# Attention and routed experts on one core: the marks of the routing made by VectorE, four chunks at a time, and the first gathers moved

**Profiler page.** How to read it: one execution, slowest core, us unless ns; L and a number is a source line. 1 busy time by engine, 2 the same in 40 slices (tenths; PEclk the granted TensorE clock), 3 DMA queues, 4 the chain that set the end, 5 groups by cost and what they waited for, 6 DMA issues and landing times.

```text
span 467.6 us, 14514 instructions
## 1 busy us (share of the span) xinstructions
PE 423.6 (91%) x4698; PEld 384.3 (82%) x4698; DVE 376.8 (81%) x1021; ACT 332.9 (71%) x844; POOL 291.5 (62%) x467
## 2 busy tenths in 40 slices
PE   7999899999998998965697479999999999999993
PEld 4988788988897887844687379999999999999993
DVE  2978999999999999895599537878878787778863
ACT  1558889999988888853675437777777777777770
POOL 2033677677776779987759966665666665664332
PEclk9999999999999999997898769999999999999998
DMA  8625355555565454112410011321212222200000
GB/s 287 239 91 187 107 160 158 164 177 177 175 207 176 140 169 137 46 57 69 146 38 13 23 57 51 100 70 54 69 50 66 64 63 66 68 25 27 20 18 2
DMA packets 23448, 46.91 MB, mean 100 GB/s; under 512 B 4683, under 2 KB 17228, under 8 KB 21200
## 3 DMA queue, kind: packets, MB, share of 16 engines
q1 hardware_dynamic: 17424, 31.82, 20.9%
q0 software_dynamic: 4992, 12.60, 8.8%
q10 hardware_dynamic: 960, 1.57, 1.0%
HBM read 35.22 MB, written 13.50 MB: 104 GB/s over the span
## 4 chain that ended last, share of the span: by engine, by line
PE 44%; DVE 30%; POOL 12%; issue 8%; DMA 2%; ACT 2%; DVEq 1%; POOLq 1%; ACTq 0%
PE ps_o L1832 18%; PE ps_qk L1806 10%; PE ps_va L1806 10%; DVE w L1072 4%; POOL wqk_b L523 4%; DVE arena L1283 3%; DVE arena L1276 2%; POOL arena L523 2%; DVE st L1286 2%; DMA w<-in_wmod 2%; DVE arena L1312 2%; DVE arena L971 2%; DVE logits L1297 2%; DVE arena L1268 1%; DVE st L884 1%
## 5 line engine op out<-in xcount | busy, mean ns | idle before, releaser
L1832 PE MATMUL ps_o<-w,arena 128*128 x912 | 106.6, 273 | 0.0
L1832 PEld LDWEIGHTS ps_o<-w,arena 128*128 128x128 f16 x912 | 87.8, 98 | 10.3 <-issue 0.5
L810 ACT ACTIVATE arena<-ps_qk,arena 128x128 f32<-128x128 f32 x156 | 44.5, 368 | 61.5 <-PE ps_qk L1806 58.7
L1417 DVE COPY w<-w 128x2048 f16 x78 | 60.3, 775 | 32.8 <-PE ps_qk L1806 26.1
L660 POOL DMA_INDIRECT out_rows<-arena,slot_token x39 | 46.4, 1190 | 33.8 <-POOL arena L654 29.8
L1403 DVE TENSOR_TENSOR arena<-arena 128x512 f16<-128x512 f32 x78 | 55.0, 705 | 9.6 <-ACT arena L818 9.5
L1806 PE MATMUL ps_qk<-arena,w 128*128 128x128 f16 x936 | 61.8, 225 | 0.9 <-issue 0.9
L1806 PE MATMUL ps_va<-arena,w 128*128 128x128 f16 x936 | 60.6, 223 | 2.0 <-DVE w L1417 2.0
L1806 PEld LDWEIGHTS ps_qk<-arena,w 128*128 128x128 f16 x936 | 58.5, 101 | 2.8 <-issue 1.9
L1806 PEld LDWEIGHTS ps_va<-arena,w 128*128 128x128 f16 x936 | 57.2, 100 | 2.7 <-DVE w L1417 2.2
L654 POOL TENSOR_TENSOR arena<-arena 128x256 f32<-128x256 f32 x38 | 27.5, 723 | 48.8 <-DVE arena L1509 48.8
(11 more groups left out here) (268 smaller groups left out, 883.4 us busy)
## 6 DMA issues: line engine op xcount, KB each, us to landing
w<-in_w_raw SPq DMA_DIRECT2D x16, 1024.0 KB, 5.5
token_rows<-arena SPq DMA_DIRECT2D x64, 128.0 KB, 2.7
arena<-in_x SPq DMA_DIRECT2D x32, 128.0 KB, 2.2
b_sb<-in_b2b SPq DMA_DIRECT2D x1, 1024.0 KB, 5.7
w<-in_wmod ACTq DMA_DIRECT2D x1, 768.0 KB, 8.4
w<-in_wqkv SPq DMA_DIRECT2D x1, 768.0 KB, 8.1
arena<-token_rows,slot_token POOLq DMA_INDIRECT x39, 3.5
out_rows<-arena,slot_token POOLq DMA_INDIRECT x39, 2.6
```

The source lines that it names most:

```text
L810: last = act.activation(hid[:, f, :], bank[("qk", "va")[h]][:, (f % 4) * P:(f % 4 + 1) * P], ACT.Relu, bias=consts_now[:, r, f:f + 1], sca ...
L1417: dve.tensor_copy(now[:, :, i * F // 2:(i + 1) * F // 2], of[:, :, i * F // 2:(i + 1) * F // 2]).then_inc(s_w1, 1)
L1832: last = pe.matmul(bank[f"o{n % 2}"][:, 0:D], hid_parts[:, r % 2, b, f, :], w[:, bass.ds(m, 1), a, f * D:(f + 1) * D].rearrange("p a d -> ...
```

**Old kernel.**

| | before |
|---|---|
| time, median of 3 runs (lowest to highest) | 469.73 us (469.01 to 469.81) |
| the profiled execution: time, span | 469.46 us, 467.6 us |
| busy: TensorE, VectorE, ScalarE, GpSimd | 423.6, 376.8, 332.9, 291.5 us |
| chain that ended last, by engine | TensorE 44%, VectorE 30%, GpSimd 12% |
| GpSimd's late marks (L523), 24 | 0.61 us each (median), from 248.0 to 271.3 us |
| GpSimd's early marks (L523), 16 | 0.60 us each (median), from 180.9 to 199.9 us |
| the chain of waits in 246 to 272 us | GpSimd: marks, 8 at a time (6.84, 6.99 and 4.67 us), and its other work between them |

**Task.**

```
h = layernorm(x) * (1 + ca) + sa
q, k, v = relu(h @ Wq.T + bq), relu(h @ Wk.T + bk), h @ Wv.T + bv
# per token t:  s = gamma*s + outer(k_t, v_t);  z = gamma*z + k_t
#               y_t = (q_t @ s) / (q_t . z + 1e-6)
x = x + ga * y
h = layernorm(x) * (1 + cb) + sb
e = argmax(h @ Wr.T + br)                       # one of 8 experts per token
x = x + gb * (relu(h @ W1[e].T + b1[e]) @ W2[e].T + b2[e])
```

**Patch.**

- Marks: VectorE makes them, four chunks in one comparison (128 x 512), the early ones in steps 28 and 29, 24 late ones behind tiles 2, 3 and 4, two operations a tile. The slot numbers are kept as halves for it. The tiles' matrix numbers are worked out behind tile 4 instead of tile 2.
- Places: GpSimd does the multiplications, an addition and a subtraction of the early places, and multiplies the early tile columns by the codes; it keeps the multiplication of the late ones. Factors of 128 are folded into earlier operations.
- Order: the early choice starts a step sooner; TensorE takes the early list's products in step 30, not 31, and the list is read in step 31, not 32.
- Gathers: GpSimd gathers tiles 0 and 1 in step 31, tile 2 in step 33 before it sets the constants of four tiles instead of two, and tile 3 in step 34, behind that step's inverse deviations.
- TensorE's filler matmuls before the first tile are 8 and 8 instead of 4 and 6.

```diff
+        s_limit, s_early, s_removed = map(sem, ("early_limits_ready", "early_step", "early_tokens_removed"))
...
-        slot_a, tile_a16 = before_a[:, 80:80 + NA], before_a[:, 96:96 + NA // 2].bitcast(F16)
+        slot_a, tile_a16 = (before_a[:, i:i + NA // 2].bitcast(F16) for i in (80, 96))
...
-            def mark_slots(of, numbers, i):
-
-                for n in range(i * MARKS, (i + 1) * MARKS):
-                    last = pool.tensor_scalar(of[:, n, :], slot_no16, numbers[:, n:n + 1], None, ALU.is_equal)
-                last.then_inc(s_bits, 1)
+            def early_places(s):
+
+                if s == NA + 9:
+                    pool.wait_ge(s_limit, 1)
+                    pool.tensor_tensor(of_experts(upto_a), of_experts(upto_a), chosen_a, ALU.mult).then_inc(s_early, 1)
+                    pool.tensor_tensor(of_experts(place_a), of_experts(place_a), by_expert(firstc_a, NA),
+                                       ALU.add).then_inc(s_early, 1)
+                if s == NA + 10:
+                    pool.wait_ge(s_early, 2)
+                    pool.tensor_tensor(place_a, place_a, upto_a, ALU.mult).then_inc(s_early, 1)
+                    pool.tensor_tensor(chosen_a, chosen_a, of_experts(upto_a), ALU.subtract).then_inc(s_removed, 1)
+                if s == NA + 13:
+                    pool.wait_ge(s_hot, 1)
+                    pool.tensor_tensor(in_tile_a, in_tile_a, code16[:, 0:NA].unsqueeze(2).to_broadcast([P, NA, TA]),
+                                       ALU.mult).then_inc(s_numbers, 1)
 
...
+            def third_gather():
+
+                pool.wait_ge(s_x1, NCH - 1)
+                gather(2)
+
+            def fourth_gather():
+
+                pool.wait_ge(s_x1, NCH)
+                gather(3)
 
...
-                constants_of(0)
-                constants_of(1)
+                for n in range(4):
+                    constants_of(n)
...
+                    if k == NCH // B + 1:
+                        fourth_gather()
...
-                if 0 <= (i := 2 * k + u - (NCH - MARKS)) < MARKS:
-                    pool.wait_ge(s_minus, 1)
-                    mark_slots(in_slot_a, slot_a, i)
+                early_places(B * k + u)
...
+                if (k, u) == (NCH // B - 1, 1):
+                    first_gathers()
                 if (k, u) == (NCH // B, 1):
-                    first_gathers()
+                    third_gather()
                     tile_constants()
 
             slots(pool, *ATT, slot)
 
-            pool.wait_ge(s_x1, NCH)
-            for n in range(2, 4):
-                gather(n)
-                constants_of(n)
...
-                if TA - 6 <= s < TA - 3:
-                    i = s - TA + 6
-                    if i == 0:
-                        pool.wait_ge(s_minus, 2)
-                        pool.wait_ge(s_hot, 2)
-                        pool.tensor_tensor(in_tile, in_tile, code16.unsqueeze(2).to_broadcast([P, NCH, TB]),
-                                           ALU.mult).then_inc(s_numbers, 1)
-                    mark_slots(in_slot, slot_f, 2 * i)
-                    mark_slots(in_slot, slot_f, 2 * i + 1)
+                if s == TA - 5:
+                    pool.wait_ge(s_hot, 2)
+                    pool.tensor_tensor(in_tile, in_tile, code16.unsqueeze(2).to_broadcast([P, NCH, TB]),
+                                       ALU.mult).then_inc(s_numbers, 1)
...
+            def mark_slots(of, numbers, i):
+
+                these = slice(i * MARKS, (i + 1) * MARKS)
+                dve.tensor_tensor(of[:, these, :], slot_no16.unsqueeze(1).to_broadcast([P, MARKS, P]),
+                                  numbers[:, these].unsqueeze(2).to_broadcast([P, MARKS, P]),
+                                  ALU.is_equal).then_inc(s_bits, 1)
 
             def early_route_1(s):
-
-                level()
-                if s == NA + 5:
-                    mark(choose(8, NA, 0))
-                    mark(dve.memset(within_a, 1.0))
-                if s == NA + 6:
-                    mark(choose(8, NA, 3))
-                if s == NA + 7:
-                    mark(dve.tensor_copy(count_a.bitcast(I32), upto_a[:, NA - 1:NE * NA:NA]))
-                if s == NA + 8:
-                    mark(dve.tensor_tensor_scan(end_a, con("ones")[:, 0:1].to_broadcast([P, NE]), full_a, 1.0,
-                                                ALU.mult, ALU.add))
-                if s == NA + 9:
-                    mark(dve.tensor_tensor(take_a, endc_a, firstc_a, ALU.subtract))
-                if s == NA + 10:
-                    mark(dve.scalar_tensor_tensor(of_experts(place_a), by_expert(firstc_a, NA), float(P),
-                                                  of_experts(place_a), ALU.mult, ALU.add))
-                if s == NA + 11:
-                    mark(dve.tensor_copy(pos_ai.bitcast(I32), pos_a))
-                    mark(dve.tensor_tensor(chosen_a, chosen_a, of_experts(upto_a), ALU.subtract))
-                if s == NA + 12:
-                    mark(dve.tensor_tensor(in_tile_a, tile_a16.unsqueeze(2).to_broadcast([P, NA, TA]),
-                                           tile_no16[:, 1:TA + 1].unsqueeze(1).to_broadcast([P, NA, TA]),
-                                           ALU.is_equal))
-                if s == NA + 13:
-                    mark(dve.tensor_reduce(tile_af, late_a, AX_X, ALU.add))
-
-            def early_route_2(s):
 
                 level()
                 if s == NA + 5:
                     mark(choose(8, NA, 1))
-                    mark(dve.memset(within_a[:, 0:NE * NA:NA], 0.0))
+                    mark(dve.memset(within_a, 1.0))
                 if s == NA + 6:
                     choose(8, NA, 4).then_inc(s_chosen, 1)
                 if s == NA + 7:
+                    hop(dve.tensor_copy(count_a.bitcast(I32), upto_a[:, NA - 1:NE * NA:NA]))
                     mark(dve.tensor_scalar(full_ai.bitcast(I32), count_a.bitcast(I32), 7, None, ALU.arith_shift_right))
                 if s == NA + 8:
-                    mark(dve.tensor_scalar(endc_a, end_a, float(TA + 1), None, ALU.min))
-                    mark(dve.tensor_tensor(first_a, end_a, full_a, ALU.subtract))
-                if s == NA + 9:
-                    mark(dve.scalar_tensor_tensor(of_experts(upto_a), by_expert(take_a, NA), float(P),
-                                                  of_experts(place_a), ALU.mult, ALU.is_gt))
-                if s == NA + 10:
-                    mark(dve.tensor_tensor(place_a, place_a, upto_a, ALU.mult))
+                    hop(dve.tensor_scalar(firstc_a, first_a, float(TA + 1), float(P), ALU.min, ALU.mult))
+                    mark(dve.tensor_tensor(take_a, endc_a, firstc_a, ALU.subtract))
                 if s == NA + 11:
-                    mark(dve.tensor_scalar(tile_ai.bitcast(I32), pos_ai.bitcast(I32), 7, None, ALU.arith_shift_right))
-                    mark(dve.tensor_scalar(slot_ai.bitcast(I32), pos_ai.bitcast(I32), P - 1, None, ALU.bitwise_and))
+                    dve.wait_ge(s_early, 3)
+                    mark(dve.tensor_reduce(pos_a, place_a.rearrange("p (e n) -> p n e", e=NE), AX_X, ALU.add))
                 if s == NA + 12:
-                    dve.tensor_tensor(in_tile_a, in_tile_a, code16[:, 0:NA].unsqueeze(2).to_broadcast([P, NA, TA]),
-                                      ALU.mult).then_inc(s_hot, 1)
+                    mark(dve.tensor_copy(slot_a, slot_ai.bitcast(I32)))
+                    mark(dve.tensor_copy(tile_a16, tile_ai.bitcast(I32)))
                 if s == NA + 13:
-                    mark(dve.tensor_scalar(tile_matrix[:, 0:TA], tile_af, 2.0, None, ALU.mult))
-
-            def early_route_3(s):
+                    mark_slots(in_slot_a, slot_a, 1)
+                if s == NA + 14:
+                    mark(dve.tensor_reduce(tile_af, late_a, AX_X, ALU.add))
+                if s == NA + 15:
+                    early_tokens()
+
+            def early_route_2(s):
 
                 level()
                 if s == NA + 5:
                     mark(choose(8, NA, 2))
+                    mark(dve.memset(within_a[:, 0:NE * NA:NA], 0.0))
+                if s == NA + 7:
+                    hop(dve.tensor_copy(full_a, full_ai.bitcast(I32)))
+                    mark(dve.tensor_tensor_scan(end_a, con("ones")[:, 0:1].to_broadcast([P, NE]), full_a, 1.0,
+                                                ALU.mult, ALU.add))
+                if s == NA + 8:
+                    dve.tensor_tensor(of_experts(upto_a), by_expert(take_a, NA), of_experts(place_a),
+                                      ALU.is_gt).then_inc(s_limit, 1)
+                if s == NA + 11:
+                    mark(dve.tensor_copy(pos_ai.bitcast(I32), pos_a))
+                if s == NA + 12:
+                    dve.tensor_tensor(in_tile_a, tile_a16.unsqueeze(2).to_broadcast([P, NA, TA]),
+                                      tile_no16[:, 1:TA + 1].unsqueeze(1).to_broadcast([P, NA, TA]),
```

(118 more changed lines are left out.)

**Estimate beforehand.** The prediction took the expert stage behind its start as bound by TensorE, which loses time to waits around the change. Its sum: 469.7 - 10.5 (late marks) - 7 (gathers), attention about 0, = 452.2 us; range 445 to 461.

**Effect.** The edit saved 1.4% of the run time.

| | before | after |
|---|---|---|
| time, median (lowest to highest) | 469.37 us (468.21 to 469.81), 4 runs | 462.76 us (461.84 to 463.54), 4 runs |
| ratio, 95% interval | | 0.9862 (0.9832 to 0.9892) |
| the profiled execution: time, span | 469.46, 467.6 us | 461.84, 459.7 us |
| busy: TensorE, VectorE, ScalarE, GpSimd | 423.6, 376.8, 332.9, 291.5 us | 423.1, 382.4, 333.0, 266.8 us |
| chain that ended last, by engine | TensorE 44%, VectorE 30%, GpSimd 12% | TensorE 75%, VectorE 12%, GpSimd 3% |

A forecast was written before the change was run, and what follows sets the result against it.

The forecast's parts named there:

- 10.5 us from the late marks: From 240 to 290 us: late marks on VectorE, about 0.65 us an operation, give back 10.5 of 16.5 us lost.
- TensorE has to wait about 2 us: Behind tile 4: the last two late mark operations follow its end, so TensorE waits about 2 us for them.
- Of the 11.8 us I give back 7: Between the stages: earlier gathers cut 7 us from TensorE's 11.8 us wait for the first two gathered tiles.
- The attention: about 0: From 180 to 200 us: four marks bring VectorE 2.6 us, five small operations leave it; net about 0.
- The way to a slower kernel: In attention and tiles, VectorE's comparison takes 2.4 us an operation, ten cost 24 us: about 476 us; chance 0.04.

**Why the prediction was partly wrong.**

The forecast was 452 us (445 to 461): 10.5 us from the late marks, 7 us from the gathers, 0 in the attention. The time was 462.76 us against 469.37. The direction was right, clear of the noise; but with a margin of 2% for "faster" the two kernels count as the same, which had been given a chance of 0.02.

- **The main cause of what was won: GpSimd no longer holds TensorE with the late marks.** The forecast named this wait (9.8 us, with a low clock behind it) as the largest term, and that was right: it fell to 4.6 us. Moving the late marks alone to VectorE in the old kernel gave 463.6 us, 5.9 us under it, and putting them back on GpSimd in the new kernel gave 468.1 us, 5.4 us over it.
- **Its size was wrong: 10.5 us forecast, about 6 measured.** The step that failed is "TensorE has to wait about 2 us" behind tile 4. It waits 4.6 us, since the last two mark operations stand in VectorE's stream behind 4.1 us of other work for tiles 4 to 7, two weight copies among it, and after a stretch from 240 to 260 us in which VectorE is busy 19.05 of 20 us. That is 2.6 us of the shortfall. The late marks took a median of 0.95 us, not 0.65, and tile 6's first matmuls, behind the wait, run at a granted clock of 0.50, the 1.2 GHz level (2.56 instead of 1.34 us). With three mark operations behind tile 2 and three behind tile 3, none behind tile 4, the wait was gone and the kernel took 459.6 us, although tile 5 then started later.
- **"Of the 11.8 us I give back 7" failed.** The wait for gathered rows went to nothing, but the whole front of the change (all but the late marks) is worth 1.35 us: with it and the old late marks the kernel took 468.1 us beside 469.5 us. The forecast named VectorE's weight pieces, logits and choice as what would hold the first tiles next; it missed that the last logits wait for the last norms on GpSimd. In both kernels gathers and constants stand in front of these norms: 6.2 us of them before, 6.4 us after, since two more tiles' constants took the place of one gather. With the attention 2.5 us later the logits came at 220.3 us instead of 217.7. VectorE idled 4.3 us for them (1.3 us before), and TensorE waited 2.0 us for the choice and 2.6 us for tile 1's weights behind it. Putting the norms first brought tile 1 3.8 us sooner but made TensorE wait 3.0 us for tile 3's rows, and only 1.1 us remained, within the intervals. Leaving GpSimd's constants out (and with them the experts' scale and bias) gave 458.9 us, 3.8 us less. So between the stages GpSimd's serial work, more than the gather's place in it, is a limit of about that size.
- **"The attention: about 0" failed**, by 2.5 us. The reading was that four marks of 0.65 us replace small operations on VectorE. But VectorE was already busy 18.02 of 20 us there, and the small operations that left it did not pay for the marks: chunk 30 is projected 1.5 us and chunk 31 2.5 us later. Making three of the four early mark operations twice, 0.68 to 1.21 us each, moved chunk 31 by another 2.0 us, net of what was late before them, so these steps pass VectorE's work on almost one to one. How much of the 2.5 us the small operations gave back, and whether the new order of the routing adds to it, was not tried apart.
- **The way to a slower kernel**, a comparison at 2.4 us an operation, did not occur: the quickest took 0.68 us, the slowest 1.22 us.

How the front's gain splits among earlier gathers, the start of the routing a step sooner and the fillers was not tried. Nor were any two of the better orders tried together.

**What to carry to other kernels.**

A wait that vanishes is worth no more than the distance to the next one: list what else the waiting engine needs at that point, and follow each back through its engine's own stream, above all on an engine that also issues the transfers. When work is moved to another engine, its place in that stream counts as much as its length: the last part of it must not stand behind the event that its reader has just passed. On an engine that is 90% busy, count added work at its full length: here three more operations of 0.68 to 1.21 us delayed the stage by 2.0 us.

**What the hardware showed that was not expected.**

A VectorE operation was held for about the whole length of a GpSimd operation beside it. In the changed kernel GpSimd multiplies the tile columns in 1.79 us, and one VectorE operation, 0.47 us elsewhere, takes 2.47 us beside it. VectorE's timeline, then GpSimd's:

```profile
251.44 2.47 DVE L1447 SCALAR_TENSOR_TENSOR arena<-mod_rows_sb,slot_late,arena 128x256 f32<-128x256 f32 x1
...
259.30 0.47 DVE L1447 SCALAR_TENSOR_TENSOR arena<-mod_rows_sb,slot_late,arena 128x256 f32<-128x256 f32 x1
```

```profile
251.83 1.79 POOL L667 TENSOR_TENSOR mod_rows_sb<-mod_rows_sb,c 128x960 f16<-128x960 f16 x1
```

The longer operation ends just behind GpSimd's, at 253.91 and 253.62 us. With three mark operations behind tile 2 and three behind tile 3 it was the weight copy beside the multiplication that took 2.74 instead of 0.68 us. The change did not bring this about: in the kernel before, the same operation met the same multiplication (246.22 us, 1.80 us long):

```profile
245.80 2.51 DVE L1426 SCALAR_TENSOR_TENSOR arena<-mod_rows_sb,slot_late,arena 128x256 f32<-128x256 f32 x1
```

In all three traces VectorE's record begins 0.4 us before GpSimd's, and it is VectorE that is held. In the changed kernel the held operation stands on the chain of waits in front of the late marks, so its 2.0 us are part of what makes them late; another place for the multiplication was not tried. The Trainium skill, "SBUF — State Buffer", section "SBUF: two separate sides", says that the two engines share one pair of ports and that it is "an exclusive lock, not a bandwidth split"; the traces agree, with 2.0 us added to VectorE's operation beside a GpSimd operation of 1.79 us. That the lock is the cause, and that it also explains the late marks of up to 1.22 us, was not tested apart.
